# The beginning of a conditioned two-layer transformer kernel: two token tiles ahead of the weights, and bias rows spread by products

## The chip, the cores and the metric

The program runs on the 8 cores of one Trainium2 chip, each core by itself, with no exchange between them. A core has TensorE (PE, matrix products into PSUM), VectorE (DVE), ScalarE (ACT), GpSimd (POOL) and SyncE (SP, here a queue that issues DMAs). Each engine works through its own instructions in order; between engines only semaphores order the work. The metric is the device time in microseconds (us) of the slowest of the 8 cores.

## The reference

A batch of 2 sequences, 2048 tokens, width D = 512, goes through two layers. The first, cut to what matters here:

```
ada = silu(context) @ W_ada + b_ada            # six parts of 512: sh, sc, g of attention and of the MLP
x = rmsnorm(group_x, scale1) * (1 + sc_msa) + sh_msa
qkv = x.reshape(windows of 128) @ W_qkv + b_qkv
q, k = rope(q), rope(k); attn = softmax(q k^T / 8)   # 8 heads of 64, within a window
x = res + g_msa * (attn v @ W_out + b_out)
h = rmsnorm(x, scale2) * (1 + sc_mlp) + sh_mlp
x = res + g_mlp * (gelu(h @ W_ff1 + b_ff1) @ W_ff2 + b_ff2)
```

The second layer has conditioned layer norms (`gamma = w @ Wg.T + bg`, `beta` likewise), attention over all 2048 tokens with 16 heads, and a residual.

## The kernel before

Four cores share a sequence. Each computes the first layer for all its 2048 tokens and the last attention for 512 of them. The phases follow one another: window attention (up to about 330 us), feed-forward (to about 700), the second layer's projection, its attention, the output. The change is in `window_attention`.

It goes through N = 16 tiles (windows) of 128 tokens and through 20 steps, pipelined over four of them: in step s, tile s is prepared (stage 0), tile s-1 is projected to q, k and v, tile s-2 has its scores, softmax and product with v, and tile s-3 its output projection. Stage 0 of a tile t is: its rows are loaded (`xw`, two buffers, t % 2), squared and summed on ScalarE (`sq`), 1/sqrt made on GpSimd (`var`, `rstd`), `normalise` on VectorE (`xn`), `turn` on TensorE (four transpositions to PSUM bank 0), `affine` on ScalarE (scale and shift by column, `hf`), `split_rows` on VectorE (`hh` = rounded, `hl` = remainder). Late in the phase some tiles of the feed-forward are prepared the same way.

Every product with weights is three products of rounded parts (lines 72, 73 and 74: `hi x lo`, `lo x hi`, `hi x hi`), so each 1 MiB chunk of weights is first rounded on ScalarE (`round_hi`, L139) and its remainder formed on VectorE (`rest_lo`, L144; for the first chunk VectorE and GpSimd take one half each, L264).

The conditioning: `silu` of the context is made first. The two urgent parts of W_ada (shift and scale of the attention) are weighed by row on VectorE (L483, L484), summed over partitions by products with ones (L626), and made into the columns that the first `affine` needs (L487 to L490). The six other parts (`PARTS`) are loaded into four staging areas, weighed on GpSimd (`weigh`, L346, L348, L350) in the steps of `WEIGH_AT`, and finished by TensorE and VectorE as eight jobs in the steps of `JOB_AT`, at each step's end. The staging areas are those of the first feed-forward weights, so SP waits for the last job (`job_mm`) in step N-6 = 10 before it loads these.

On each engine the order within a step is written by hand. On TensorE: transpositions of the roped q and k (L672), projection 0, scores (L686), projections 1 and 2, transpositions of the probabilities (L699), `turn` (L660), output projection, product with v (L721), job. On VectorE: remainder of the output rows (L549), first addition of the q, k bias (L558), maximum (L565), second addition (L569), `normalise` (L461), division of the probabilities (L580), rope (L586, L588, L590, L596), `split_rows` (L539, L541), gate and residual (L601, L606), job. On ScalarE: copies (L404), square (L421), exponentials (L427), copies, `affine` (L392). SP issues all loads in one queue; in step s it issues tile s, the store of tile s-4 and the residual rows of tile s-3. Before, the biases b_qkv, b_ada (gate part) and b_out are spread over the 128 partitions by broadcast DMAs (768, 256 and 256 KB).

Of the kernel before, what the change touches and what calls it, by code (L numbers as in the profile page):

```python
# [155 lines left out]
def window_attention(nc, whole, common, dram, x1, mods, cols, ff_first, ff_rows, T):  # L156
# [6 lines left out]
    with ExitStack() as stack:  # L163
# [106 lines left out]
        def sync(sp, beside):  # L270
            def step(s_):
                for t, w in stage0(s_):

# [16 lines left out]

            for s_ in range(STEPS):
                step(s_)
                if s_ == 0:

                    for n, part in enumerate((SH0, SC0)):
                        for half in range(2):
                            at = slice(half * C // 2, (half + 1) * C // 2)
                            sp.dma_start(urgent[n][:, at], part_source(part)[:, at]).then_inc(urgent_loaded[2 * n + half], 16)
                    weights.load(sp, 0)
                if s_ == 1:  # L300
                    weights.load(sp, 1)
                    sp.dma_start(bqkv[:].rearrange("p a b -> p (a b)"), dram["b_qkv0"].partition_broadcast(P)).then_inc(const_loaded, 16)
                    sp.dma_start(cos[:], dram["cos"]).then_inc(const_loaded, 16)
                    sp.dma_start(sin[:], dram["sin"]).then_inc(const_loaded, 16)
                    weights.load(sp, 2)

                    sp.dma_start(gate[:], dram["b_ada"][G0 * D:(G0 + 1) * D].partition_broadcast(P)).then_inc(gate_loaded, 16)
                    sp.dma_start(gbias[:], dram["b_out"].partition_broadcast(P)).then_inc(gate_loaded, 16)
                    sp.dma_start(staged[0][:], part_source(G0)).then_inc(part_loaded[0], 16)
                    weights.load(sp, 3)  # L310
                    for i in range(1, len(staged)):
                        sp.dma_start(staged[i][:], part_source(PARTS[i])).then_inc(part_loaded[i], 16)  # L312
                    sp.dma_start(rows_buf[:].rearrange("o n d -> o (n d)"),
                                 dram["vectors"][ROWS_AT:TURNED_ROWS, :].rearrange("(o r) p -> o (r p)", o=1)).then_inc(row_loaded, 16)
# [20 lines left out]
        def gpsimd(pool):  # L335
# [15 lines left out]

            def step(s_):
                for t, _ in stage0(s_):
                    p = t % 2

                    wait(pool, sq_done, t + 1)
                    pool.tensor_tensor(var[:, p:p + 1], ss[:, p:p + 1], common.eps[:], ALU.add).then_inc(var_done, 1)  # L357
                    wait(pool, var_done, t + 1)
                    pool.tensor_tensor(rstd[:, p:p + 1], var[:, p:p + 1], common.half[:], ALU.pow).then_inc(rstd_done, 1)
# [1702 lines left out]
```

## Time and profile before

| | |
|---|---|
| runs | 1109.9, 1118.6, 1123.33 us; median 1118.6 |
| profiled execution, slowest core (core 5) | span 1112.2 us |
| spans of cores 0 to 7 | 1111.0, 1105.2, 1107.2, 1102.4, 1105.4, 1112.2, 1111.1, 1105.1 |
| busy on core 5 | PE 91%, DVE 62%, ACT 39%, POOL 35% |
| chain that ended last | PE 72%, DVE 11%, DMA 8%, SP's queue 4% |

A row of the timeline gives start, duration, engine and line, operation, out<-in, how many instructions are merged, and in brackets how long the engine stood idle before and what ended the wait. "SPq" and "ACTq" are an engine's issuing of DMAs. Times are from the span's start. An fp32 product of 512 columns shows as two entries.

### The profile page before, as it was taken

How to read it: one execution, taken by the hardware profiler on the slowest of the kernel's cores; microseconds unless marked ns; L12 is line 12 of the kernel's file. 1: busy time of each engine (PE TensorE's matmuls, PEld its weight loads, DVE VectorE, ACT ScalarE, POOL GpSimd, SP SyncE). 2: the span in 40 equal slices, each digit the busy share in tenths (PEclk: the TensorE clock that was granted, in tenths of full speed). 3: DMA queues.
4: the chain of work that ended last, by engine and by line, in shares of the span. 5: the costliest groups of instructions: out<-in, count | busy, mean ns of one | idle time of the engine just before them, and what ended most of it. 6: DMA issues, size and time to landing. Idle time of an engine off the chain costs nothing.

```text
span 1112.2 us, 13363 instructions; the slowest of 8 cores (1102.4 to 1112.2 us)
## 1 busy us (share of the span) xinstructions
PE 1010.2 (91%) x4989; PEld 732.0 (66%) x4989; DVE 690.0 (62%) x941; ACT 430.9 (39%) x1015; POOL 384.3 (35%) x229
## 2 busy tenths in 40 slices
PE   3779999999999999999999999796896999999888
PEld 2557677777877887887887888674674443545343
DVE  4787777787764534243334354664655678787987
ACT  2334334555553412211221222531430565655654
POOL 1553511112101222022022031303101798888873
PEclk9879999999999999999999999986997899999988
DMA  9803101312127201101101311876755907020101
GB/s 251 228 11 115 47 29 58 131 40 75 50 74 210 96 10 48 57 9 48 57 10 48 123 39 51 208 151 158 176 99 133 217 1 180 1 77 1 58 1 38
DMA packets 52828, 94.97 MB, mean 85 GB/s; under 512 B 4550, under 2 KB 13078, under 8 KB 51483
## 3 DMA queue, kind: packets, MB, share of 16 engines
q1 hardware_dynamic: 52524, 94.02, 31.1%
q8 instruction: 39, 0.64, 0.2%
q14 instruction: 25, 0.20, 0.1%
q10 hardware_dynamic: 240, 0.11, 0.1%
HBM read 69.92 MB, written 24.13 MB: 85 GB/s over the span
## 4 chain that ended last, share of the span: by engine, by line
PE 72%; DVE 11%; DMA 8%; SPq 4%; issue 2%; ACT 2%; POOL 0%; DVEq 0%; POOLq 0%; ACTq 0%
PE psum L72 16%; PE psum L74 16%; PE psum L73 16%; PE psum L1663 5%; PE psum L1689 4%; PE psum L1651 4%; DMA k_hl<-qkv_fl 4%; DMA all_kst<-k_hl 3%; DVE l_acc L1606 2%; DVE win_pr L580 2%; PE psum L721 2%; SPq L312 1%; PE psum L699 1%; PE psum L672 1%; PE psum L686 1%
## 5 line engine op out<-in xcount | busy, mean ns | idle before, releaser
L1540 ACT ACTIVATE l_prob<-psum 128x512 f32<-128x512 f32 x256 | 134.9, 602 | 126.3 <-PE psum L1663 119.9
L1517 POOL TENSOR_TENSOR l_acc<-l_acc,l_prob 128x2048 f32<-128x2048 f32 x33 | 155.2, 4703 | 28.5 <-ACT l_prob L1540 25.2
L923 DVE CAST ff_gh<-ff_g 128x512 fp32r<-128x512 f32 x64 | 34.8, 543 | 173.4 <-ACT ff_g L887 170.9
L1558 DVE TENSOR_REDUCE all_mx<-psum 128x1 f32<-128x512 f32 x192 | 119.6, 681 | 35.9 <-PE psum L1651 35.7
L887 ACT ACTIVATE ff_g<-psum,l_cols 128x512 f32<-128x512 f32 x64 | 44.1, 690 | 246.9 <-PE psum L74 246.8
L72 PE MATMUL psum<-win_wqkv_hi,win_hl 128*128 128x512 f32 x192 | 80.8, 421 | 11.0 <-DVE win_hl L541 9.3
L72 PE MATMUL psum<-l_rows_hi,l_w_lo 128*128 128x512 f32 x208 | 82.1, 395 | 0.0
L1663 PE MATMUL psum<-all_qst,all_kst 98*128 98x512 f32 x192 | 77.9, 443 | 4.5 <-ACT l_prob L1540 4.5
L74 PE MATMUL psum<-l_rows_hi,l_w_hi 128*128 128x512 f32 x208 | 81.3, 391 | 0.0
L73 PE MATMUL psum<-l_rows_lo,l_w_hi 128*128 128x512 f32 x208 | 81.1, 390 | 0.0
L73 PE MATMUL psum<-win_wqkv_lo,win_hh 128*128 128x512 f32 x192 | 77.4, 403 | 0.0
L74 PE MATMUL psum<-win_wqkv_hi,win_hh 128*128 128x512 f32 x192 | 77.3, 403 | 0.0
L72 PE MATMUL psum<-ff_w_hi,ff_gl 128*128 128x512 f32 x192 | 75.7, 394 | 0.0
L74 PE MATMUL psum<-ff_w_hi,ff_gh 128*128 128x512 f32 x192 | 74.9, 390 | 0.0
L73 PE MATMUL psum<-ff_w_lo,ff_gh 128*128 128x512 f32 x192 | 74.7, 389 | 0.0
L357 POOL TENSOR_TENSOR win_var<-win_ss,all_eps 128x1 f32<-128x1 f32 x20 | 5.7, 285 | 192.1 <-ACT win_sq L421 192.1
L1247 DVE TENSOR_REDUCE all_mx<-psum 128x1 f32<-128x512 f32 x64 | 43.4, 688 | 45.9 <-PE psum L1308 45.6
L1663 PEld LDWEIGHTS psum<-all_qst,all_kst 98*128 98x128 f32 x192 | 36.7, 199 | 44.2 <-ACT l_prob L1540 29.5
L427 ACT ACTIVATE win_pr<-psum,win_negmax 128x128 f32<-128x128 f32 x128 | 45.0, 381 | 46.8 <-DVE win_negmax L565 46.8
L1651 PE MATMUL psum<-all_kst,all_qst 96*128 96x512 f32 x128 | 55.5, 438 | 2.5 <-DVE all_mx L1558 2.3
L879 POOL TENSOR_TENSOR ff_xo<-ff_xo,ff_xres 128x512 f32<-128x512 f32 x16 | 21.1, 1355 | 100.2 <-DVE ff_xo L974 100.2
L868 POOL TENSOR_TENSOR ff_var<-ff_ss,all_eps 128x1 f32<-128x1 f32 x12 | 5.5, 462 | 141.7 <-ACT ff_xn L908 141.7
(232 smaller groups left out, 2393.4 us busy)
## 6 DMA issues: line engine op xcount, KB each, us to landing
all_kst<-k_hl SPq DMA_DIRECT2D x24, 256.0 KB, 7.4
ff_w_raw<-in_w_ff SPq DMA_DIRECT2D x5, 1024.0 KB, 16.6
win_xw<-in_x SPq DMA_DIRECT2D x16, 256.0 KB, 3.1
win_xres<-in_x SPq DMA_DIRECT2D x16, 256.0 KB, 2.8
x<-win_xo SPq DMA_DIRECT2D x16, 256.0 KB, 2.0
ff_xw<-x SPq DMA_DIRECT2D x16, 256.0 KB, 2.6
ff_xres<-x SPq DMA_DIRECT2D x16, 256.0 KB, 4.6
x<-ff_xo SPq DMA_DIRECT2D x16, 256.0 KB, 2.0
```

Source lines behind the costliest of these rows:

```text
L72: pe.matmul(out, lhs[1], rhs[0], start=start, stop=False)
L73: pe.matmul(out, lhs[0], rhs[1], start=False, stop=False)
L74: return pe.matmul(out, lhs[0], rhs[0], start=False, stop=stop)
L427: e = act.activation(pr[:, h], score(h), ACT.Exp, bias=negmax[:, 4 * (h % 2) + h // 2:4 * (h % 2) + h // 2 + 1], accum_out=sums[:, h:h + 1])
L887: act.activation(g[:, c_ % 2], ps_f[c_ % 2], ACT.Gelu_apprx_tanh, bias=cols[:, COL["b_ff1"] + c_:COL["b_ff1"] + c_ + 1]).then_inc(gelu_don ...
L1247: dve.tensor_reduce(mx[:, n * NB + b:n * NB + b + 1], ps_mx[:, reduced[0] % 2, :], AX.X, ALU.max).then_inc(max_done, 1)
L1517: pool.tensor_tensor(a, first, prob[:, kt % RING], ALU.add).then_inc(pool_done, 1)
L1540: act.activation(prob[:, kt % RING, h], ps_st[:, BANK[HG * kt + h], :], ACT.Exp).then_inc(exp_done, 1)
L1558: dve.tensor_reduce(mx[:, n:n + 1], ps_mx[:, BANK[n], :], AX.X, ALU.max).then_inc(max_done, 1)
L1651: pe.matmul(ps_mx[:, BANK[n], :], qst[item % KBUFS][0:96, h, t * P:(t + 1) * P], kst[item % KBUFS][0:96, h, k * D:(k + 1) * D], start=True ...
L1663: pe.matmul(ps_st[:, BANK[n], :], kst[item % KBUFS][:, h, kt * P:(kt + 1) * P], qst[item % KBUFS][:, h, :], start=True, stop=True).then_in ...
L1689: mm = pe.matmul(ps_o[HD * h:HD * h + HD, :], vt[p][:, kt, HD * h:HD * h + HD], prob[:, kt % RING, h, :], start=kt == 0, stop=kt == KT - 1 ...
```

## The change

Two tiles (`FIRST = 2`) go through stage 0 ahead of the step loop, on every engine. Tiles 2 and 3 are loaded from ScalarE's queue as soon as tiles 0 and 1 are normalised. The three biases are loaded as rows on one partition; TensorE multiplies each of five rows of 512 by a row of ones into five PSUM banks, and ScalarE copies these to `bqkv`, `gate` and `gbias`. The loads ahead of the loop have a new order on SP. The steps of `weigh` and of the jobs from the fourth on, and of the next weights' rounding and remainder, move by one.

```diff
-        ROUND_NEXT, REST_NEXT = {N - 5: 0, N - 4: 1}, {N - 4: 0, N - 3: 1}
+        ROUND_NEXT, REST_NEXT = {N - 4: 0, N - 3: 1}, {N - 3: 0, N - 2: 1}
-        WEIGH_AT = {1 + i: i for i in range(len(PARTS))}
+        WEIGH_AT = {step: i for i, step in enumerate([1, 2, 3, 5, 6, 7])}
-        JOB_AT = {2 + j: j for j in range(len(JOBS))}
+        JOB_AT = {step: j for j, step in enumerate([2, 3, 4, 6, 7, 8, 9, 10])}
+        FIRST = 2
-            return [(t, ORDER[t]) for t in STAGE0.get(s_, [])]
+            return [(t, ORDER[t]) for t in STAGE0.get(s_, []) if t >= FIRST]
...
             def step(s_):
                 for t, w in stage0(s_):
+                    if t < 2 * FIRST:
+                        continue
...
+            for t in range(FIRST):
+                spread_of(t)
+            first_rest(pool, slice(0, C // 2), half_lo)
...
+            for n, to in enumerate([bqkv[:, 0], bqkv[:, 1], bqkv[:, 2], gate[:], gbias[:]]):
+                act.wait_ge(spread_mm, n + 1)
+                act.activation(to, psum[:, SPREAD_BANKS[n], :], ACT.Copy).then_inc(spread_done, 1)
+            for t in range(FIRST):
+                square(t)
+            for t in range(FIRST):
+                affine(t, t)
+                act.wait_ge(xn_done, t + 1)
+                act.dma_start(xw[:, t], dram["x"][(t + FIRST) * P:(t + FIRST + 1) * P, :]).then_inc(x_loaded[t], 16)
+            weights.round_hi(act, 1)
             for s_ in range(STEPS):
                 step(s_)
-                for n in {0: (1, 2), 1: (3,)}.get(s_, ()):
-                    weights.round_hi(act, n)
+                if s_ == 1:
+                    weights.round_hi(act, 2)
+                    weights.round_hi(act, 3)
...
                 if n == 1:
-                    normalise(0)
+                    for t in range(FIRST):
+                        normalise(t)
...
                     dve.tensor_tensor(qk[:, 0:D], ps_mm[:, 0, :], bqkv[:, 0, :], ALU.add).then_inc(qkv_out, 1)
+                    if w1 == 0:
+                        weights.rest_lo(dve, 2)
...
+            for t in range(FIRST):
+                split_rows(t, t)
+            weights.rest_lo(dve, 1)
...
+            def spread():
+
+                pe.wait_ge(const_set, 3)
+                pe.wait_ge(bias_loaded, 48)
+                for n, bias in enumerate(bias_rows):
+                    pe.matmul(psum[:, SPREAD_BANKS[n], :], ones[0:1, :], bias, start=True, stop=True).then_inc(spread_mm, 1)
...
+            spread()
             turn(0)
             urgent_parts()
+            turn(1)
```

SP's queue at the program's beginning (`l_rows` are the urgent parts, `win_wqkv` and `win_wout` the four chunks of weights, `l_w_0` with `in_w_ada` the staged parts). Before:

```order
L280 DMA win_xw<-in_x 128x512
L298 DMA l_rows_raw_hi<-in_w_ada 128x2x512 x2
L298 DMA l_rows_raw<-in_w_ada 128x2x512 x2
L135 DMA win_wqkv_raw<-in_w_qkv 128x4x512
L280 DMA win_xw<-in_x 128x512
L135 DMA win_wqkv_raw<-in_w_qkv 128x4x512
L302 DMA win_bqkv<-in_b_qkv 128x1536
L303 DMA win_cos<-in_cos 128x64
L304 DMA win_sin<-in_sin 128x64
L135 DMA win_wqkv_raw<-in_w_qkv 128x4x512
L307 DMA win_gate<-in_b_ada 128x512
L308 DMA win_gbias<-in_b_out 128x512
```

and of the change:

```order
L298 DMA win_xw<-in_x 128x512
L299 DMA win_rows<-in_b_qkv 1x1536
L300 DMA win_rows<-in_b_ada 1x512
L301 DMA win_rows<-in_b_out 1x512
L302 DMA win_xw<-in_x 128x512
L306 DMA l_rows_raw_hi<-in_w_ada 128x2x512 x2
L306 DMA l_rows_raw<-in_w_ada 128x2x512 x2
L135 DMA win_wqkv_raw<-in_w_qkv 128x4x512
L308 DMA win_cos<-in_cos 128x64
L309 DMA win_sin<-in_sin 128x64
L135 DMA win_wqkv_raw<-in_w_qkv 128x4x512 x2
L135 DMA win_wout_raw<-in_w_out 128x4x512
```

The broadcasts are gone, tile 1 stands ahead of the urgent parts, and the output weights ahead of all staged parts (before, one staged part stood ahead of them).

VectorE, from the columns of scale and shift to the rope of tile 0. Before:

```order
L264 TENSOR_TENSOR win_wqkv_lo<-win_wqkv_raw,win_wqkv_hi 128x1024
L539 CAST win_hh<-win_hf 128x512
L541 TENSOR_TENSOR win_hl<-win_hf,win_hh 128x512
L144 TENSOR_TENSOR win_wqkv_lo<-win_wqkv_raw,win_wqkv_hi 128x2048 x2
L558 TENSOR_TENSOR win_qk<-psum,win_bqkv 128x512
L569 TENSOR_TENSOR win_qk<-psum,win_bqkv 128x512
L461 TENSOR_SCALAR win_xn<-win_xw,win_rstd 128x512
L586 TENSOR_TENSOR win_rot<-win_qk,win_sin 128x16x32
```

and of the change (the semaphores waited for are shown with them):

```order
L563 CAST win_hh<-win_hf 128x512 [waits win_affine_done]
L565 TENSOR_TENSOR win_hl<-win_hf,win_hh 128x512 [waits win_hh_done]
L563 CAST win_hh<-win_hf 128x512 [waits win_affine_done]
L565 TENSOR_TENSOR win_hl<-win_hf,win_hh 128x512 [waits win_hh_done]
L144 TENSOR_TENSOR win_wqkv_lo<-win_wqkv_raw,win_wqkv_hi 128x2048 [waits win_w_hi_done]
L583 TENSOR_TENSOR win_qk<-psum,win_bqkv 128x512 [waits win_spread_done,win_const_loaded,win_qkv_mm]
L144 TENSOR_TENSOR win_wqkv_lo<-win_wqkv_raw,win_wqkv_hi 128x2048 [waits win_w_hi_done]
L596 TENSOR_TENSOR win_qk<-psum,win_bqkv 128x512 [waits win_qkv_mm]
L612 TENSOR_TENSOR win_rot<-win_qk,win_sin 128x16x32 [waits win_qkv_out]
```

The split of tile 1 now stands ahead of the remainder of the second chunk, the remainder of the third between the two additions, and `normalise` of tile 1 is gone from this place.

TensorE around steps 9 to 11 (L641 and L677 are jobs, `win_qkr` marks a step's beginning). Before:

```order
L721 MATMUL psum<-win_prt,win_v 64x128 x8
L641 MATMUL psum<-l0_w1_0_raw_56,win_ones 1x512
L672 MATMUL psum<-all_ident,win_qkr 128x128 x8
...
L721 MATMUL psum<-win_prt,win_v 64x128 x8
L672 MATMUL psum<-all_ident,win_qkr 128x128 x8
```

and of the change:

```order
L757 MATMUL psum<-win_prt,win_v 64x128 x8
L677 MATMUL psum<-l0_w1_0_raw_hi_55,win_ones 1x512
L709 MATMUL psum<-all_ident,win_qkr 128x128 x8
...
L757 MATMUL psum<-win_prt,win_v 64x128 x8
L677 MATMUL psum<-l0_w1_0_raw_56,win_ones 1x512
L709 MATMUL psum<-all_ident,win_qkr 128x128 x8
```

The last job (of `l0_w1_0_raw_56`) moves from the end of step 9 to the end of step 10. SP's queue reads alike in both at this place; of the change:

```order
L287 DMA win_xw<-in_x 128x512 [waits win_xn_done]
L291 DMA x<-win_xo 128x512 [waits win_x1_done]
L296 DMA win_xres<-in_x 128x512 [waits win_x1_done]
L135 DMA l_w_0_raw<-in_w_ff 128x4x512 [waits win_job_mm]
L135 DMA l_w_0_raw<-in_w_ff 128x4x512
L287 DMA win_xw<-in_x 128x512 [waits win_xn_done]
```

The first row loads tile 10, the last one tile 11; between them stand the two loads that wait for the last job.

## Rows read from the trace of the kernel before

**Rows 1.** The page's strip of forty slices: TensorE's granted clock in tenths.

```profile
PEclk9879999999999999999999999986997899999988
```

**Rows 2.** Timeline of core 5, first 30 us: start, duration, instruction, idle time before.

```profile
6.33 0.40 PE L618 MATMUL psum<-all_ident,win_turned 80*128 80x80 f32 x1 [6.33 <-DMA all_ident<-in_ident]
8.28 0.61 POOL L359 TENSOR_TENSOR win_rstd<-win_var,all_half 128x1 f32<-128x1 f32 x1
13.60 2.39 DVE L484 SCALAR_TENSOR_TENSOR l_rows_raw<-l_rows_raw,win_silu 128x512 f32<-128x512 f32 x3
16.04 1.87 PE L626 MATMUL psum<-win_ones,l_rows_raw 128*128 128x1 f32 x8 [1.01 <-DVE l_rows_raw L484]
18.21 0.16 DVE L490 SCALAR_TENSOR_TENSOR l_cols<-l_cols 128x4 f32<-128x4 f32 x1
23.79 0.79 PE L72 MATMUL psum<-win_wqkv_hi,win_hl 128*128 128x512 f32 x1 [5.88 <-DVE win_hl L541]
```

**Rows 3.** Timeline of core 5, 29 to 68 us.

```profile
29.83 2.29 DVE L144 TENSOR_TENSOR win_wqkv_lo<-win_wqkv_raw,win_wqkv_hi 128x2048 fp32r<-128x2048 f32 x1 [3.90 <-ACT win_wqkv_hi L139]
32.04 0.68 DVE L558 TENSOR_TENSOR win_qk<-psum,win_bqkv 128x512 f32<-128x512 f32 x1
33.63 0.68 DVE L586 TENSOR_TENSOR win_rot<-win_qk,win_sin 128x512 f32<-128x512 f32 x1
37.84 1.09 PE L672 MATMUL psum<-all_ident,win_qkr 128*128 128x128 f32 x8 [1.56 <-DVE win_qkr L596]
38.13 3.61 POOL L346 TENSOR_TENSOR l_w_raw_hi<-l_w_raw_hi,win_silu 128x2048 f32<-128x2048 f32 x1 [5.33 <-DMA l_w_raw_hi<-in_w_ada]
52.30 0.63 ACT L421 ACTIVATE win_sq<-win_xw 128x512 f32<-128x512 f32 x1 [7.80 <-DMA win_xw<-in_x]
67.87 1.04 PE L672 MATMUL psum<-all_ident,win_qkr 128*128 128x128 f32 x8
```

**Rows 4.** Timeline of core 4, 34 to 65 us.

```profile
34.66 4.09 DVE L586 TENSOR_TENSOR win_rot<-win_qk,win_sin 128x512 f32<-128x512 f32 x1
34.33 3.87 POOL L346 TENSOR_TENSOR l_w_raw_hi<-l_w_raw_hi,win_silu 128x2048 f32<-128x2048 f32 x1 [0.50 <-DMA l_w_raw_hi<-in_w_ada]
45.50 1.97 PE L672 MATMUL psum<-all_ident,win_qkr 128*128 128x128 f32 x8 [8.19 <-DVE win_qkr L596]
49.65 0.63 ACT L421 ACTIVATE win_sq<-win_xw 128x512 f32<-128x512 f32 x1 [1.55 <-DMA win_xw<-in_x]
64.23 1.09 PE L672 MATMUL psum<-all_ident,win_qkr 128*128 128x128 f32 x8 [0.58 <-DVE win_qkr L596]
```

**Rows 5.** Timeline of core 5: single operations of which the prediction takes a duration.

```profile
19.17 1.49 ACT L392 ACTIVATE win_hf<-psum,l_cols 128x128 f32<-128x128 f32 x4
21.50 1.91 ACT L139 ACTIVATE win_wqkv_hi<-win_wqkv_raw 128x2048 fp32r<-128x2048 f32 x1 [0.84 <-DMA win_wqkv_raw<-in_w_qkv]
66.04 1.99 PE L641 MATMUL psum<-l_w_raw_hi,win_ones 128*128 128x512 f32 x2
128.54 1.02 PE L641 MATMUL psum<-l_w_raw,win_ones 128*1 128x512 f32 x2
```

**Rows 6.** Core 5, steps 10 to 12; the landing row is tile 11, issued at 203.07.

```profile
202.02 1.00 SPq L135 DMA_DIRECT2D l_w_raw<-in_w_ff  x2
...
DMA to landing us min/median/max: 9.4/9.4/9.4
216.56 1.09 PE L672 MATMUL psum<-all_ident,win_qkr 128*128 128x128 f32 x8
218.70 0.65 ACT L421 ACTIVATE win_sq<-win_xw 128x512 f32<-128x512 f32 x1
222.86 0.37 ACT L427 ACTIVATE win_pr<-psum,win_negmax 128x128 f32<-128x128 f32 x1 [1.62 <-DVE win_negmax L565]
227.22 1.04 PE L699 MATMUL psum<-all_ident,win_pr 128*128 128x128 f32 x8
232.41 1.09 PE L672 MATMUL psum<-all_ident,win_qkr 128*128 128x128 f32 x8
```

More of the change, by code:

```diff
@@ new lines, in sync @@
+            sp.dma_start(xw[:, 1], dram["x"][P:2 * P, :]).then_inc(x_loaded[1], 16)
+            for n, part in enumerate((SH0, SC0)):
+                for half in range(2):
+                    at = slice(half * C // 2, (half + 1) * C // 2)
+                    sp.dma_start(urgent[n][:, at], part_source(part)[:, at]).then_inc(urgent_loaded[2 * n + half], 16)
+            weights.load(sp, 0)
+            sp.dma_start(cos[:], dram["cos"]).then_inc(const_loaded, 16)
+            sp.dma_start(sin[:], dram["sin"]).then_inc(const_loaded, 16)
@@ L291, in sync @@
+            for n in (1, 2, 3):
+                weights.load(sp, n)
+            for i in range(len(staged)):
+                sp.dma_start(staged[i][:], part_source(PARTS[i])).then_inc(part_loaded[i], 16)
+            sp.wait_ge(spread_mm, len(bias_rows))
+            sp.dma_start(rows_buf[:].rearrange("o n d -> o (n d)"),
+                         dram["vectors"][ROWS_AT:TURNED_ROWS, :].rearrange("(o r) p -> o (r p)", o=1)).then_inc(row_loaded, 16)
             for s_ in range(STEPS):
                 step(s_)
[L293 to L314, printed above, removed]
@@ L350, in weigh, with spread_of @@
                 pool.tensor_tensor(t[:, 0], t[:, 0], t[:, 1], ALU.add).then_inc(weighed, 1)
+            def spread_of(t):
+                p = t % 2
+                wait(pool, sq_done, t + 1)
+                pool.tensor_tensor(var[:, p:p + 1], ss[:, p:p + 1], common.eps[:], ALU.add).then_inc(var_done, 1)
+                wait(pool, var_done, t + 1)
+                pool.tensor_tensor(rstd[:, p:p + 1], var[:, p:p + 1], common.half[:], ALU.pow).then_inc(rstd_done, 1)
             def step(s_):
                 for t, _ in stage0(s_):
[L354 to L359, printed above, removed]
+                    spread_of(t)
                 w, p, k = back(s_, 3)
@@ L379, in scalar, with square @@
             act.activation(sig[:], cols[:, COL["cond"]:COL["cond"] + C], ACT.Exp, scale=-1.0).then_inc(sig_done, 1)
+            def square(t):
+                p0 = t % 2
+                wait(act, x_loaded[p0], 16 * (t // 2 + 1))
+                wait(act, sq_done, t)
+                wait(act, var_done, t - 1)
+                act.activation(sq[:], xw[:, p0], ACT.Square, scale=D ** -0.5, accum_out=ss[:, p0:p0 + 1]).then_inc(sq_done, 1)
             def affine(t, w0):
```

34 lines of the change are left out of this document (18 added, 16 removed).

## The prediction

> **What bounds the kernel now.** I read the strip of forty slices first. TensorE is busy at nine tenths or more nearly everywhere; its granted clock sinks in the second and third slice [rows 1]. So the middle of the kernel moves as one block, and a change of the beginning is worth what it does to the moment at which that block starts. I then read the timeline of the first 70 us, by engine, for the slowest core (core 5) and for core 4, which ends 6.8 us earlier. I mark time by the eight transpositions of the roped q and k (L672): they open each step on TensorE. T2, T3, T11 and T12 are their starts in steps 2, 3, 11 and 12.
>
> On core 5 the first projection starts at 23.79, T2 is 37.84 and T3 67.87 [rows 2, 3]. Step 2 thus takes 30 us, where core 4 needs 18.7 [rows 4]. Its square waited 7.80 us for token tile 2, which SP had queued behind all weights; it came at 52.30 [rows 3]. From T3 to T11 core 5 takes 148.7 us, step 11 takes 15.85 [rows 3, 6].
>
> **The beginning, step by step.** The chain to the first projection now begins with five fp32 products on TensorE. The same shape took 1.99 us at the lower clock level and 1.02 at the higher, for its two entries [rows 5]; five lie between 5.1 and 10.0 us. TensorE comes out of idleness, so I take two slow and three fast: 7.0. They start when L618 ends, 6.7 [rows 2], and end at about 14. ScalarE copies each behind its product; no such copy stands in the rows, the square of the same shape takes 0.65 [rows 6], so the last adds 0.7. Two squares at 0.8 (L421 with its accumulator read) give 16.3. Then rstd of tile 1 on GpSimd (0.61 for its second operation, 1.05 with the first and the hand-overs), its normalisation 0.5, then VectorE's weighing of the second urgent part, 0.5 plus 2.39, to 20.75 [rows 2]. Before, it ended at 15.99 and the last small addition (L490) at 18.37, which is 2.4 later. So scale and shift are made at 23.2, 4.8 late. The affine step (1.49 [rows 5]), cast and remainder (about 0.65 each, like the 0.68 of L586) give the first projection at 26.0. That is only 2.2 late, since before ScalarE was rounding w0 in between.
>
> Tile 1 now follows at once: affine 1.5, an issue of 0.5 (half of 1.00 for two [rows 6]), rounding of w1 1.91 [rows 5], its remainder 2.29 [rows 3], an addition 0.65, w2's remainder 2.2, an addition 0.65: the rope begins at 35.6. Before it began at 33.63 and ended 4.2 later, at 37.84 [rows 3]. Free of trouble T2 would be 39.8.
>
> It isn't free. In [rows 4] core 4 shows what happens when GpSimd's weighing (L346, 34.33) runs under the rope: L586 takes 4.09 instead of 0.68 us, and the rope ends 10.8 us after it began. What releases L346 is the load of the first staged part. Before, 7.8 MiB were queued up to its end, 1.25 of them the broadcasts; now 7.6, and two tiles on the other queue. It came at 34.33 on core 4 and 38.13 on core 5 [rows 3, 4]; I expect it between. With the rope starting at 35.6, T2 is 39.8 at best (no overlap), 46.4 at worst (35.6 + 10.8), and I take 45. What is better than on core 5 is what follows: tile 1 is ready, and tiles 2 and 3 left 20 us earlier. Core 4's step 2 is the model: 18.7 us, 1.55 of them a wait of its square for tile 2 [rows 4]. I take 18. **T3 = 63.0** (61.4 to 65.1), against 67.87: 4.9 gained.
>
> Tiles 2 and 3 are issued at about 25 and 28, and the square needs the first at T2 + 2.6. A tile with nothing ahead of it in its queue squares without a wait at 218.70 [rows 6], so I count them as hidden; that the loads of SP's queue share the way with them is a rival below. They cost ScalarE two issues.
>
> The removed broadcasts bring w2 and the staged parts sooner. L558 stood behind the remainder of w2, to 32.1 [rows 3], and w2 behind the broadcast; in the chain above w2 is wanted at 29.8 on ScalarE, when w1 is rounded, so this gain is spent on the later start. The copies that replace the broadcasts end at 14.7, and their first reader is the addition at 32: cover 17 us.
>
> **The middle.** Six parts are weighed as before, and four of the steps 3 to 10 have one, as before (3, 5, 6, 7 for 3, 4, 5, 6). The jobs move by one step from the fourth on. I keep 148.7: T11 = 211.7. If an overlap falls otherwise it is a microsecond either way.
>
> **Step 11, where it is given back.** Job 7, the last, moves from the end of step 9 to the end of step 10. SP waits for it before the two 1 MiB loads of w1 and w2, and token tile 11 is queued behind them. Before, this wait ended a step early: loads at 202.02, the tile 1 us later, landed after 9.4 [rows 6], so at 212.5, 6.2 us before its square at 218.70. Now the loads go at T11 + 0.1, the tile at T11 + 1.2, and it lands at T11 + 10.6. The square was at T11 + 2.1; it and the eight exponentials behind it on ScalarE (T11 + 6.3 before) are held. They start at 10.6 + 0.8 = 11.4, 5.1 late. TensorE transposed the probabilities at T11 + 10.7 without a wait and had about 0.4 of slack: stall 4.7. After it TensorE begins slow (0.79 for the first product after the 5.88 us wait at 23.79 [rows 2]); for some 2 us of work I add 0.8. Step 11 is then 15.85 + 5.5 = 21.3 us. Bounds: 0 if the tile came in 3 us, 7 if the clock stays low for longer. The moves of the next weights' rounding and remainder (11 to 14) exchange one step for the next and cost nothing net: VectorE's 2.29 us lie beside 12 products each.
>
> **Sum:** 211.7 + 21.3 = 233.0 for T12, before 232.41: **+0.6 us**. Behind it all is the block. On core 5 that makes 1112.8 against 1112.2 (the profiled execution). That execution lies between the runs shown (1109.9, 1118.6, 1123.33). By the median it would be 1119.2; the middle of the four readings is 1115.4. I put the forecast between both, 1116.
>
> **Rivals.**
> - *The tile of step 11 isn't late* (faster, -5 us): if it lands within 6 us of T11 the square meets the exponentials' old start, and the 4.9 of the beginning stay: 1107.3 by the profile, 1110 to 1113 as measured. For it: other cores could have quicker loads. Against: 2 MiB lie in front of it, in one queue.
> - *The beginning gains more* (-10 or so): weighing late, rope free, T3 at 60, and step 11 short. 1102 by the profile. Against: GpSimd's weighings 0 and 1 (7 to 8 us each) must both end before step 2's end.
> - *The spread is late* (slower, +6): everything of the beginning waits for five products. If the three short rows land at 12 us, behind tile 0 and against the weights' traffic, or all products run at the lower level, the scale is made 5 us later, T2 near 50, T3 near 68; with the stall of step 11 the total is 1118. It decides from about 11 us of landing on. Against: the two loads ahead of L618 were there at 6.33 [rows 2].
> - *Tiles 2 and 3 come with the last loads* (slower, +3): sharing the way with some 8 MiB, tile 2 would come about when it did on core 4, whose square began at 49.65 [rows 4]. Mine is due at 47.6, so T3 and the total are 2 later: 1115 by the profile. For it: on core 5 a tile behind loads came at 52.30 [rows 3]. Against: these two are in a queue by themselves. The Trainium skill ("DMA: Bandwidth & Descriptors", Issuing engines are not separate DMA queues) says that DMAs of different engines run on the same sixteen engines and interleave, and that a second issuer saves only issue time; by that rule the move of the tiles buys little. No row before has a tile on ScalarE's queue.
> - *The change isn't felt at all*: the slowest core sets the time, and core 4 had T3 at 64.23 already, with 1105.4 at the end. It would then lose the whole stall: up to 4 us longer, and cores draw together.
>
> **How the numbers follow.** Gain and loss cancel: 0.56. Step 11's tile in time: 0.17. More gained: 0.07. Late spread: 0.11. Tiles 2 and 3 late: 0.05. The cores drawn together with the stall alone: 0.04. The likeliest is 1116 to 1119 by itself; runs of before spread by 6 us either way of their middle, and the rivals reach from -10 to +6. Range 1106 to 1125. About 1% (11 us) is what a measurement of this kernel can tell from no change. Only the second rival with a part of the first comes there on the fast side, 0.12; on the slow side the third with the clock against it, 0.07; within 1%, 0.81.
>
> **What would show it.** Five products L654 in 5 to 10 us from 6.7; first projection near 26; a rope with instructions of 3 to 4 us under L346's successor; T3 near 63 on all cores, with no wait for tile 2; two loads of w_ff just behind the step 11 transpositions; the square of step 11 waiting for a DMA some 8 us, and T12 - T11 near 21. It is wrong if the first projection is past 30, if T3 is below 60, or if step 11 takes 16.

## The result, and the profile after

| | before | after |
|---|---|---|
| median, runs timed side by side | 1115.6 us (20 runs) | 1121.6 us (20 runs) |
| ratio after/before | | 1.0048, 95% interval 1.0029 to 1.0066 |
| profiled execution, slowest core | 1112.2 us (core 5) | 1122.4 us (core 7) |
| spans of cores 0 to 7, after | | 1111.7, 1102.6, 1115.6, 1121.2, 1106.6, 1111.2, 1115.3, 1122.4 |

The change costs 0.5%, about 5.4 us. I had forecast a gain and a loss that cancel, 1116. One of the 20 runs of the change (1156.1 us, one die at a lower clock) is in the median and left out of the ratio. The table has the two profiled executions: the start of the eight opening transpositions of steps 2, 3, 11, 12 and 17 (L672 before, L709 after), as the mean of eight cores:

| | T2 | T3 | T11 | T12 | T17 | from T17 to the end |
|---|---|---|---|---|---|---|
| before | 41.6 | 65.7 (64.2 to 67.9) | 214.9 | 230.7 | 313.3 | 794.2 |
| after | 45.3 | 62.8 (61.9 to 64.5) | 212.2 | 234.5 | 318.0 | 795.3 |

So the beginning gives 2.9 us, T3 to T11 takes 0.2 back, step 11 takes 6.5 (22.4 against 15.8), the steps 12 to 16 take 0.9, and the rest 1.2: 5.9 us in the mean span. The page's strip of the granted clock, which answers to [rows 1]: the 7 of the third slice is gone, and there are a new 8 in the fifth and one in the ninth (224 to 253 us), behind the stall of step 11.

```profile
PEclk9899899989999999999999999997797799999988
```

The beginning, timeline of core 7, which answers to [rows 2]:

```profile
4.72 8.87 PE L654 MATMUL psum<-win_rows,win_ones 1*128 1x512 f32 x10 [0.30 <-DMA win_rows<-in_b_out]
13.62 0.60 ACT L454 ACTIVATE win_gbias<-psum 128x512 f32<-128x512 f32 x1 [1.11 <-PE psum L654]
14.92 0.63 ACT L396 ACTIVATE win_sq<-win_xw 128x512 f32<-128x512 f32 x1
17.68 2.39 DVE L508 SCALAR_TENSOR_TENSOR l_rows_raw<-l_rows_raw,win_silu 128x512 f32<-128x512 f32 x3
22.29 0.45 DVE L514 SCALAR_TENSOR_TENSOR l_cols<-l_cols 128x4 f32<-128x4 f32 x1
25.52 0.80 PE L72 MATMUL psum<-win_wqkv_hi,win_hl 128*128 128x512 f32 x1
```

All five products run at the slow price, 8.87 us for ten entries (the first record of a granted clock is at about 30 us, so here only the durations tell the level), but they start 2 us sooner than I had them, since the rows had landed by 4.7. The last copy is at 13.62, the columns are ready at 22.7, the first projection starts at 25.52. The same core from there to T3, which answers to [rows 3, 4]:

```profile
34.36 3.60 POOL L351 TENSOR_TENSOR l_w_raw_hi<-l_w_raw_hi,win_silu 128x2048 f32<-128x2048 f32 x1 [11.64 <-DMA l_w_raw_hi<-in_w_ada]
35.09 3.42 DVE L612 TENSOR_TENSOR win_rot<-win_qk,win_sin 128x512 f32<-128x512 f32 x1
45.25 1.97 PE L709 MATMUL psum<-all_ident,win_qkr 128*128 128x128 f32 x8 [8.12 <-DVE win_qkr L622]
47.75 0.62 ACT L396 ACTIVATE win_sq<-win_xw 128x512 f32<-128x512 f32 x1
49.32 3.60 POOL L351 TENSOR_TENSOR l_w_raw<-l_w_raw,win_silu 128x2048 f32<-128x2048 f32 x1
56.19 0.86 DVE L484 TENSOR_SCALAR win_xn<-win_xw,win_rstd 128x512 f32<-128x512 f32 x1
62.80 1.09 PE L709 MATMUL psum<-all_ident,win_qkr 128*128 128x128 f32 x8 [0.57 <-DVE win_qkr L622]
```

The first weighing (L351) falls on the rope (L612: 3.42 us instead of 0.68), T2 is 45.25, the square of tile 2 has no DMA wait, and T3 is 62.80. Step 11, which answers to [rows 6]:

```profile
212.91 1.02 PE L677 MATMUL psum<-l_w_raw,win_ones 128*1 128x512 f32 x2
213.87 1.09 PE L709 MATMUL psum<-all_ident,win_qkr 128*128 128x128 f32 x8
213.97 0.93 SPq L135 DMA_DIRECT2D l_w_raw<-in_w_ff  x2
214.94 0.50 SPq L287 DMA_DIRECT2D win_xw<-in_x  x1
225.45 0.63 ACT L396 ACTIVATE win_sq<-win_xw 128x512 f32<-128x512 f32 x1 [9.32 <-DMA win_xw<-in_x]
229.45 1.97 PE L736 MATMUL psum<-all_ident,win_pr 128*128 128x128 f32 x8 [4.78 <-DVE win_pr L606]
237.11 1.09 PE L709 MATMUL psum<-all_ident,win_qkr 128*128 128x128 f32 x8
```

The job's product (L677) ends, the two loads go, the tile behind them is issued at 214.94, and its square waits 9.32 us for it. Two windows of the same core: busy time of PE, PEld, DVE, ACT and POOL, then granted clock, DMA share and GB/s. In the first TensorE is busy for 1.22 us of 6. In the second it is busy throughout but at 0.62 of the clock, most of it at the lower of its two levels (1.2 GHz). There a product of the chain takes 0.43 us (from 232.27 on) and not 0.23:

```profile
224.00:230.00 6.00, 1.22 (x6) 0.74 (x5) 2.83 (x5) 3.51 (x18) 1.97 (x3) 0.81 0.44 169
230.00:236.00 6.00, 6.00 (x23) 4.89 (x21) 5.30 (x8) 2.70 (x6) 0.00 (x0) 0.62 0.01 3
```

And the chain of waits of core 7 through that place:

```profile
212.99 0.96 PE psum L677 x2
213.97 0.38 SPq L135
214.39 0.51 SPq L135
214.94 10.49 DMA win_xw<-in_x
225.45 0.73 ACT win_sq L396 x2
...
234.40 0.37 PE psum L74
234.77 0.23 PE psum L72
```

The last two rows are the return to the higher level, 5 us after TensorE had work again.

### The profile page after: what moved, and what is told of

It is laid out like the page before. It is cut to its first block, busy times and chain, and to the rows that moved or that the text cites. A ratio compares the mean times of both kernels' runs of the same rounds, so it can differ in the third digit from the quotient of the medians.

```text
span 1122.4 us, 13393 instructions; the slowest of 8 cores (1102.6 to 1122.4 us)
## 1 busy us (share of the span) xinstructions
PE 1021.3 (91%) x4999; PEld 736.8 (66%) x4999; DVE 686.6 (61%) x941; ACT 434.2 (39%) x1020; POOL 379.4 (34%) x229
## 4 chain that ended last, share of the span: by engine, by line
PE 71%; DVE 12%; DMA 9%; issue 4%; ACT 2%; SPq 1%; POOL 0%; DVEq 0%; POOLq 0%
PE psum L72 16%; PE psum L73 16%; PE psum L74 16%; PE psum L1701 5%; PE psum L1727 4%; PE psum L1689 4%; DMA k_hl<-qkv_fl 4%; DMA all_kst<-k_hl 3%; DVE win_pr L606 1%; PE psum L709 1%; PE psum L757 1%; PE psum L723 1%; PE psum L736 1%; PE psum L1706 1%; PE psum L1346 1%
## 5 line engine op out<-in xcount | busy, mean ns | idle before, releaser
L1555 POOL TENSOR_TENSOR l_acc<-l_acc,l_prob 128x2048 f32<-128x2048 f32 x33 | 156.0, 4728 | 29.4 <-ACT l_prob L1578 26.3
L1596 DVE TENSOR_REDUCE all_mx<-psum 128x1 f32<-128x512 f32 x192 | 119.5, 681 | 35.9 <-PE psum L1689 35.8
## 6 DMA issues: line engine op xcount, KB each, us to landing
ff_w_raw<-in_w_ff SPq DMA_DIRECT2D x5, 1024.0 KB, 15.6
```

What stands on the lines that cost most here:

```text
L1555: pool.tensor_tensor(a, first, prob[:, kt % RING], ALU.add).then_inc(pool_done, 1)
L1596: dve.tensor_reduce(mx[:, n:n + 1], ps_mx[:, BANK[n], :], AX.X, ALU.max).then_inc(max_done, 1)
```

## The experiments

The runs e1 to e4, e5 to e7 with c_after, f1 to f3, and g1 to g3 were each made on one chip, with runs of the kernel before among them. "Old tables" means the changed kernel with the three lines of tables as they were. Of the times behind a ratio I also give the mean span of the cores, since it doesn't hang on which core of eight happens to be the last. In some executions pairs of cores ran for about 160 us at a granted clock of 0.81 (last section); "undisturbed" cores are the others.

**Step 11: the tile ahead of the weights (e1).**

```diff
-                if s_ == N - 6:
+                if s_ == N - 5:
                     sp.wait_ge(job_mm, len(JOBS))
                     for n in range(2):
                         next_weights.load(sp, n)
```

> The change, with one edit: SP issues token tile 11 (and the store and residual rows of step 11) ahead of its wait for the last job and the two 1 MiB loads of the next weights. Theory 1 (the changed kernel loses its time in step 11, where tile 11 stands behind 2 MiB): step 11 shrinks from 20.7 to 24.1 us on the eight cores to about 16, the square waits for no DMA, and the total falls by 5 to 8 us, to 0.997 to 1.000 of the kernel before. Rival (step 11's long time is the loads' traffic itself or the job on TensorE, whatever SP's order): step 11 stays above 19 us, the total within 2 us of the changed kernel's. Rival 2 (the beginning is what costs): the total stays above 1.003.

Measured on core 6:

```profile
212.65 1.09 PE L709 MATMUL psum<-all_ident,win_qkr 128*128 128x128 f32 x8
213.94 1.00 SPq L135 DMA_DIRECT2D l_w_raw<-in_w_ff  x2
214.79 0.64 ACT L396 ACTIVATE win_sq<-win_xw 128x512 f32<-128x512 f32 x1
223.29 1.04 PE L736 MATMUL psum<-all_ident,win_pr 128*128 128x128 f32 x8
```

The loads leave as late as in the changed kernel, but nothing of the step is queued behind them: the square has no wait, the probabilities are transposed 10.6 us after the step's start, and step 11 takes 15.8 to 15.9 us on all eight cores. The wait was the queue, as the chain said. Still the ratio was 1.0105 (1.0082 to 1.0128), and the expected total was missed. In the profile cores 0 to 5 ran at 0.81; on cores 6 and 7 T12 was 227.9 and T17 311.3. That isn't the whole of it: the undisturbed cores of its executions had a mean span of 1110.0 us, those of the kernel before beside it 1104.1. So e1 shows the stall gone from step 11, and no gain in the time.

**The tables apart from the beginning (e2, f1, e3, e4).** e2 and f1 are one kernel, the new beginning with the old tables; e3 is the kernel before with the new tables; e4 is the new beginning with only the rounding and remainder of the next weights moved.

```diff
-        WEIGH_AT = {step: i for i, step in enumerate([1, 2, 3, 5, 6, 7])}
+        WEIGH_AT = {1 + i: i for i in range(len(PARTS))}
-        JOB_AT = {step: j for j, step in enumerate([2, 3, 4, 6, 7, 8, 9, 10])}
+        JOB_AT = {2 + j: j for j in range(len(JOBS))}
-        ROUND_NEXT, REST_NEXT = {N - 4: 0, N - 3: 1}, {N - 3: 0, N - 2: 1}
+        ROUND_NEXT, REST_NEXT = {N - 5: 0, N - 4: 1}, {N - 4: 0, N - 3: 1}
```

> The change with the old tables of steps: weighings in 1 to 6, jobs in 2 to 9, rounding of the next weights in 11 and 12, remainders in 12 and 13. All of the new beginning stays. Theory 1: the new beginning by itself is a gain of some 3 us in the start of step 3 (mean of the cores 62.8 against 65.7), step 11 takes 15.9 again, steps 12 to 15 take 66.8; total 0.996 to 0.999 of the kernel before. Rival (the beginning costs too, what the start of step 3 gains is lost in steps 3 to 10): total at or above 1.001.

> The kernel before, with only the moved steps of weighings, jobs, rounding and remainders. Theory 1: step 11 takes 20 to 24 us instead of 15.85, step 14 18.2 instead of 16.4, the rest is the same; total 1.006 to 1.008 of the kernel before (7 us slower). Rival (the stall needs the new beginning): step 11 at 16, total 1.000 to 1.002.

> The change with weighings and jobs in the old steps, but rounding and remainders of the next weights in the new ones (12, 13 and 13, 14). Against the kernel with all old steps it tells what the later remainder costs. Theory 1: step 14 takes 18.2 us and steps 12 to 15 together 0.9 to 1.5 us more than with the old steps; step 11 takes 15.9 or a little less (no rounding in it). Rival (the remainder is free wherever it stands, and step 14 was long in the changed kernel for what step 11 left behind): step 14 at 16.5 as before.

> The same kernel as e2 (new beginning, old tables of steps), once more, on one chip with the two below. If the long stretch at a granted clock of 0.81 on pairs of cores belongs to this beginning as it is, at least one pair shows it in every execution (core clocks of 0.93 to 0.943), on this chip too, and the ratio is 1.007 to 1.010. If it belonged to the chip of e2, no pair does, and the ratio is 0.996 to 0.999: T12 is 2.7 us before that of the kernel before, as on the undisturbed cores of e2.

| | T3 | T11 | T12 | T17 | ratio (95%) |
|---|---|---|---|---|---|
| e3, all cores | 64.6 | 214.3 | 235.7 | 319.2 | 1.0063 (1.0021 to 1.0105) |
| e2, undisturbed cores 4 to 7 | 62.7 | 212.1 | 228.0 | 310.6 | 1.0095 (1.0075 to 1.0115) |
| f1, six undisturbed cores | 62.3 | 212.2 | 228.0 | 310.8 | 1.0016 (0.9988 to 1.0044) |
| e4, six undisturbed cores | 63.2 | 212.3 | 228.2 | 311.7 | 1.0078 (1.0053 to 1.0102) |

e3 holds the whole loss without the new beginning: step 11 takes 21.5 us, step 14 18.2. This is its place on core 0, where the square waits for the DMA again:

```profile
211.45 0.93 SPq L135 DMA_DIRECT2D l_w_raw<-in_w_ff  x2
220.54 0.63 ACT L421 ACTIVATE win_sq<-win_xw 128x512 f32<-128x512 f32 x1 [6.92 <-DMA win_xw<-in_x]
224.54 0.66 PE L699 MATMUL psum<-all_ident,win_pr 128*128 128x128 f32 x4 [2.39 <-DVE win_pr L580]
```

e2 and f1 hold the gain without the loss: T12 2.7 us ahead of the first profile of the kernel before, T17 2.5 to 2.7 (1.4 to 1.5 and 1.3 to 1.5 ahead of the second, g1 below). That isn't seen in their times: 1.0016 in f1, where the mean span of the undisturbed cores was 1106.6 against 1104.4 us before. e2's 1.0095 missed its forecast (0.996 to 0.999), with a pair at 0.81 in every execution. e4 puts a price on the moved rounding and remainder alone: step 14 takes 18.2 instead of 16.4 us and step 12 0.9 less, so T17 is 0.9 later than in f1. In the changed kernel's step 14 (core 7) the second remainder stands ahead of the maximum on VectorE, so the exponentials and the transpositions behind them come late:

```profile
275.69 2.28 DVE L144 TENSOR_TENSOR l_w_lo<-l_w_raw,l_w_hi 128x2048 fp32r<-128x2048 f32 x1
277.89 1.22 DVE L592 TENSOR_REDUCE win_negmax<-psum 128x8 f32<-128x1024 f32 x1
281.65 0.66 PE L736 MATMUL psum<-all_ident,win_pr 128*128 128x128 f32 x4 [0.76 <-DVE win_pr L606]
283.05 0.66 PE L736 MATMUL psum<-all_ident,win_pr 128*128 128x128 f32 x4 [0.74 <-DVE win_pr L606]
```

**Both kernels once more, side by side (g1, g2).** Was the one profile of the kernel before a late one?

> The kernel before, unchanged, with a profile of its own on the chip of the two below: a second account of where its cores stand at T3, T11 and T17. The one profile of it has T3 65.7 as a mean of its cores (64.2 to 67.9) and T17 313.3, and 794 us behind T17. If that profile stands for the kernel: T3 65 to 66, T17 312 to 314. If it was a late one (tile 2 behind all loads): T3 64 to 65, T17 310 to 312, and the new beginning gains only 1 to 2 us.

> The changed kernel, unchanged, beside the kernel before on one chip. Theory 1: T3 62 to 63, step 11 21 to 23 us, step 14 18.2, T17 318 on cores without a long stretch at a granted clock of 0.81, and 3 to 6 us more than the kernel before in all. If pairs at 0.81 from about 54 to 211 us show here too, they cost an affected core about 8 us more and the ratio is 1.01, if none does 1.005.

g1 had T3 64.4 (61.6 to 66.1), T11 213.6, T12 229.5, T17 312.1. g2's undisturbed cores 2, 3, 6 and 7 had T3 62.6, T11 212.6, T12 234.5, T17 318.0; the last two are to the tenth those of the first profile of the changed kernel. So the beginning gains 1.8 to 2.9 us at T3, and the first profile of before stood 1.2 us late at T17. All four executions of the changed kernel had a pair at 0.81 here, and g2 has no ratio of its own.

**What bounds T3 (e5, f2, f3, g3).** e5: GpSimd waits for the rope. f2: that and tiles 2 and 3 on SP. f3: tiles on SP, weighings in steps 2 to 7. g3: the kernel before with the weighings in steps 2 to 7.

```diff
+                if s_ == 1:
+                    wait(pool, rope_done, 1)
                 if s_ in WEIGH_AT:
                     weigh(WEIGH_AT[s_])
```

```diff
-        WEIGH_AT = {1 + i: i for i in range(len(PARTS))}
+        WEIGH_AT = {2 + i: i for i in range(len(PARTS))}
```

> The changed beginning with the old tables of steps (as e2), and GpSimd waits for the rope of tile 0 before it weighs the first staged part. Theory 1 (the weighing slows the rope, and the two weighings must end before step 2 does, so they bound T3): T2 40 to 41 instead of 45, T3 still 62 to 64, step 11 15.8. Rival (T2 alone sets T3): T2 40, T3 58 and the total 5 us below e2 on undisturbed cores. If a loaded first 50 us is what lowers the granted clock of pairs of cores afterwards, their number may change; no forecast of it.

> e5 and e6 together: GpSimd waits for the rope of tile 0 before its first weighing, and tiles 2 and 3 are issued by SP behind all loads; old tables of steps. Theory 1 (the two weighings of the first staged parts bound T3): T2 40, T3 62 to 64, T17 310, ratio 0.996 to 1.0. Rival (both edits add up): T3 60 or earlier. For the granted clock: no pair at 0.81 if the pause of TensorE that ends step 2 (about 6 us at 50 to 56 in e5) is what matters; some pairs if only the queue of the tiles does.

> As e6 (new beginning, tiles 2 and 3 on SP, old tables of jobs and of the next weights), but the weighings stand in steps 2 to 7 and not 1 to 6: one each step, and none ahead of step 2. Theory 1 (two weighings bound T3, and each step with one takes 20.6 us where one without takes 16.7): T2 40, T3 57 to 59, then five steps of 20 to 21, T8 161 to 163, T12 226 to 228, about 1 us better than e6 in all, ratio 0.995 to 0.999. Rival (T3 is bound by the loads of the parts or by step 2's own chain): T3 61 or later, and the total 3 to 4 us above e6.

> The kernel before with nothing changed but the steps of the weighings: 2 to 7 and not 1 to 6. Theory 1 (in the old beginning, too, the weighings bound step 2, and the rope of tile 0 is slowed by the first): T2 38, step 2 18 to 24 depending on when tile 2 lands behind the loads (49 to 52), so T3 60 to 62, step 7 4 us longer, T12 229 to 231 against 230.7, ratio 0.997 to 1.0. Rival (the whole gain seen with weighings from step 2 on needs tiles 1 and 2 prepared early): T3 64 or later and ratio 1.001 to 1.004.

e5 took T2 from 45 to 39.9 and left T3 at 63.5; f2 had 39.7 and 63.4, and the ratios were 0.9993 (0.9965 to 1.0021) and 1.0027 (0.9986 to 1.0069). So T3 didn't hang on the rope in these kernels. Core 0 of e5 shows what did:

```profile
38.96 5.58 POOL L351 TENSOR_TENSOR l_w_raw_hi<-l_w_raw_hi,win_silu 128x2048 f32<-128x2048 f32 x1 [16.77 <-DVE win_qkr L624]
48.61 0.55 POOL L363 TENSOR_TENSOR win_rstd<-win_var,all_half 128x1 f32<-128x1 f32 x1
49.13 3.60 POOL L351 TENSOR_TENSOR l_w_raw<-l_w_raw,win_silu 128x2048 f32<-128x2048 f32 x1
49.20 3.81 DVE L486 TENSOR_SCALAR win_xn<-win_xw,win_rstd 128x512 f32<-128x512 f32 x1 [1.54 <-POOL win_rstd L363]
53.13 2.62 DVE L608 TENSOR_TENSOR win_pr<-win_pr,win_rsum 128x512 f32<-128x512 f32 x1
```

The rstd of tile 2 is queued behind the first weighing on GpSimd, and `normalise` starts 0.07 us after the second weighing and ends 0.3 after that one's first operation: 3.81 us instead of 0.48; the division of the probabilities behind it takes 2.62 instead of 0.69. The Trainium skill ("SBUF — State Buffer", Who interferes with whom) says that VectorE and GpSimd share a pair of memory ports, that the one which issues first holds it for its whole instruction, and that the other, if it needs it, is blocked until then; the ends of these rows agree.

f3 has no weighing ahead of step 2: T2 39.6, **T3 57.4**, then five steps of 20.2 to 20.8, T12 224.9, T17 307.5, the earliest of all. On its core 4 the rstd of tile 2 (43.00 to 43.55) stands ahead of the first weighing, and T3 is 56.56:

```profile
43.52 3.60 POOL L349 TENSOR_TENSOR l_w_raw_hi<-l_w_raw_hi,win_silu 128x2048 f32<-128x2048 f32 x1
56.56 1.09 PE L705 MATMUL psum<-all_ident,win_qkr 128*128 128x128 f32 x8 [0.58 <-DVE win_qkr L618]
```

Its ratio is 0.9996 (0.9964 to 1.0029), the mean span of its undisturbed cores 1103.3 against 1104.4. It can't be told from the kernel before. That it beats the changed kernel (1.0048) is likely and not shown, since the two did not run on one chip. g3 missed my forecast, and settled the rest: in the old beginning the same edit left T3 at 64.5 (T2 38.0), because tile 2 waits for its load whatever GpSimd does, 7.2 to 7.9 us on all eight cores. Core 0:

```profile
50.19 0.63 ACT L421 ACTIVATE win_sq<-win_xw 128x512 f32<-128x512 f32 x1 [7.80 <-DMA win_xw<-in_x]
51.77 3.60 POOL L346 TENSOR_TENSOR l_w_raw_hi<-l_w_raw_hi,win_silu 128x2048 f32<-128x2048 f32 x1
```

Step 7 then pays for the sixth weighing, T17 is 316.0 and the ratio 1.0045 (1.0017 to 1.0072). In the old beginning the loads bind T3 once the weighings are out of the way; in the new one the weighings bind it.

**What the parts of the beginning do (e6, e7).** Both have the old tables. e6: tiles 2 and 3 on SP behind all loads. e7: broadcast DMAs in place of the products.

```diff
                 affine(t, t)
-                act.wait_ge(xn_done, t + 1)
-                act.dma_start(xw[:, t], dram["x"][(t + FIRST) * P:(t + FIRST + 1) * P, :]).then_inc(x_loaded[t], 16)
```

> As e2, but tiles 2 and 3 are issued by SP behind all loads of the beginning, as before the change, and not by ScalarE. Theory 1 (a tile behind the loads comes when they are through, and this set T3 of the slower cores): the square of tile 2 waits for the DMA 1 to 5 us on most cores, T3 64 to 66 (e2: 62.6). Rival (the move of the tiles buys nothing, since all queues share the same way): T3 62 to 63 as in e2 and no wait of the square over 1 us.

> As e2, but the five products and copies are gone and the biases are spread by broadcast DMAs as before the change, at their old places among the loads. Theory 1 (the five products hold up scale and shift by about 5 us, the broadcasts hold up the third chunk and the staged parts by about as much): the first projection at 22 to 24 instead of 25.5, first weighing on GpSimd 2 to 4 us later than 34.4, T3 62 to 64. Rival (the broadcasts are what the beginning waited for): T3 65 or later.

| mean of 8 cores | first weighing starts | tile 2 waited for | T2 | T3 | T17 | ratio (95%) |
|---|---|---|---|---|---|---|
| kernel before (two profiles) | 36.2, 35.8 | 0.3 to 8.6 us | 41.6, 41.2 | 65.7, 64.4 | 313.3, 312.1 | |
| changed kernel | 34.1 | no | 45.3 | 62.8 | 318.0 | 1.0048 |
| e6 | 31.3 | no | 44.5 | 61.9 | 309.8 | 0.9992 (0.9949 to 1.0036) |
| e7 | 40.0 | no | 39.2 | 63.0 | 309.6 | 1.0000 (0.9975 to 1.0025) |

e6 refutes my ground for moving the tiles: behind all loads they still came in time (issued from 28.28 on, square at 46.18 without a wait on core 0), and the first weighing starts at 31.3, where it starts at 33.1 to 34.1 in the seven profiles with the tiles on ScalarE's queue and nothing else changed ahead of step 2 (33.6 in c_after, on the chip of e6). The Trainium skill ("DMA: Bandwidth & Descriptors", Issuing engines are not separate DMA queues), which the prediction named, says that all issuers share the same sixteen DMA engines. These starts agree, with the opposite sign to my rival: the two tiles on ScalarE's queue pushed back what SP had queued. e7 shows where the gain of the loads comes from: with the broadcasts the first weighing starts at 40.0, six microseconds later than with the products (33.6 in c_after). Three windows from 26 to 32 us: the kernel before (core 5), e7 (core 0), the changed kernel (core 7); the last two numbers are DMA share and GB/s:

```profile
26.00:32.00 6.00, 5.04 (x20) 3.67 (x18) 2.17 (x1) 2.52 (x3) 1.51 (x1) 1.00 0.89 126
```

```profile
26.00:32.00 6.00, 5.34 (x17) 3.92 (x17) 5.10 (x5) 3.58 (x2) 0.00 (x0) 1.00 0.69 114
```

```profile
26.00:32.00 6.00, 5.26 (x15) 3.83 (x15) 4.22 (x5) 6.00 (x7) 0.00 (x0) 1.00 1.00 325
```

With broadcasts 95 to 282 GB/s move in this window on the sixteen cores of the two profiles, in the changed kernel 307 to 339. It is the time in which two of the broadcasts land: `gate` and `gbias` at 29.4 and 33.1 on core 5 before, at 30.5 and 34.2 on core 0 of e7. I read that as the price of the broadcasts, which take more of the way than their 1.25 MiB. That they cost the load path some 6 us is shown by e7; why they move so slowly is not. In e7 the late load even helps the rope, which on most cores is over when the weighing starts (T2 39.2), and T3 comes out the same.

## Why the prediction was wrong

- **The base of the gain: wrong.** "T3 = 63.0 against 67.87: 4.9 gained." T3 was 62.8. But 67.87 was the latest of eight cores; their mean was 65.7 and, in a second execution, 64.4. I took core 5 as the base because its span was the longest. A core's span is T17 plus a later part that differs more between cores (in g1 the longest span, 1114.1, was that of core 6 with T3 at 63.3, while core 4 with 66.1 had 1109.3). Taken on the mean the gain at T3 is 1.8 to 2.9 us.
- **The spread: its end right, by two errors that cancel, which is luck.** 7.0 us forecast, 8.87 measured; start 6.7 forecast, 4.7 measured. Columns at 23.2 forecast, 22.7 measured; first projection 26.0 against 25.5. Of my bounds, the one with all products at the lower price was near the truth.
- **T2 and T3: right in size, T3 not in its path.** 45 against 45.3; 63.0 against 62.8; the weighing under the rope is in the rows. But I added 18 us to T2, as if T3 followed it. With the rope freed T2 came 5 us sooner and T3 didn't (e5, f2); the two weighings set it, as e5's rows and f3 show.
- **Tiles 2 and 3: hidden, as said,** but they would have been hidden on SP too (e6).
- **T3 to T11: 148.7 forecast, 149.4 measured.**
- **Step 11: mechanism right, one term too small.** Loads at T11 + 0.1, tile at T11 + 1.1, its square 10.5 us later (9.4 forecast), the probabilities' transposition at T11 + 15.6 instead of 10.7, a stall of 4.9: near the forecast. The clock was the miss: I gave it 0.8 us. From the transposition of the probabilities to T12 core 7 took 7.7 us, core 5 before 5.2 [rows 6], so the lower level cost 2.5. The step took 23.2 on core 7 and 22.4 in the mean, not 21.3.
- **Steps 12 to 16: wrong.** "Exchange one step for the next and cost nothing net." The step to which the second remainder moved, 14, had no slack on VectorE: 0.9 us (e4, e3).
- **The broadcasts: priced by their bytes alone.** I counted 7.8 MiB against 7.6 up to the first staged part and expected it between 34.33 and 38.13. It came at 34.1 in the mean (36.2 before). e7 puts the price of the broadcasts at some 6 us, the net gain is 2.1. The new order of the loads and the two tiles on ScalarE's queue lie between; how much each took was not measured apart.
- **"Behind it all is the block": wrong.** From T17 to the first transposition of `qkv_xn`, at the start of the second layer's projection (about 705 us), all sixteen profiles take 387.5 to 388.0 us in the mean of their cores, so up to there the block moves as one. Behind it lies a stretch, about 725 to 857 us, that doesn't: see below.

In sum I had +0.6. With the mean as the base (2.9, or 1.8 by g1) and 6.5 for step 11 and 0.9 for steps 12 to 16, it is +4.5 to +5.6; measured +5.4. This agreement takes the gain at T3 as kept to the end, which f1 and f3 don't bear out, so it is no proof of the single terms. The firmest is the price of the moved tables: they alone cost 0.6% in e3, and on the chip of c_after the undisturbed cores had a mean span of 1109.4 us with them and 1104.2 to 1105.7 with the old ones (e5 to e7). My last rival, the loss without the gain, at "up to 4 us" with a chance of 0.04, came nearest. I had described it and priced it too low: four of the eight cores stood at 64.2 to 64.4 before.

What stays open is why the gain of 2.5 us at T17 in f1 isn't in its time, and why f3, 4.6 us ahead of g1 at T17, gains only 1.1 in the mean span. The part behind T17 was 799.3 us in f3 and 795.5 in g1; nothing in it was changed. The traces show where the difference lies. From the first product of keys and queries (`all_kst`, `all_qst`) to the first transposition of the maxima (`all_m`) in the second layer, f3 takes 134.7 us in the mean of its cores, g1 131.2 and the first profile of the kernel before 130.7; what follows takes 253.7 to 255.1 in all sixteen profiles, whose means for the stretch itself lie between 125.6 and 134.7. Within f3 it runs from 125 to 139 us by core. Core 4 of f3, and core 4 of g1:

```profile
717.90:857.00 139.10, 106.20 (x418) 82.95 (x418) 75.90 (x127) 35.73 (x71) 15.33 (x20) 0.85 0.67 138
```

```profile
723.60:855.90 132.30, 105.86 (x419) 82.65 (x419) 75.62 (x126) 35.74 (x71) 15.47 (x20) 0.85 0.68 146
```

f3's core enters 5.7 us sooner and leaves 1.1 later, TensorE being busy for the same 106 us. By the profile TensorE stands idle there for the loads of the keys above all (`all_kst<-k_hl`), 28.4 us in f3 and 22.7 in g1. What makes these loads come later was not tested, and one profile of a kernel can't tell an effect of the beginning from chance.

## What to carry to other kernels

Credit a gain against the mean of the cores and not against the slowest one, and look in the stages behind it for one that waits for loads and could swallow it. A stall in the common middle is paid by all cores. When a job that releases large loads is moved a step later, look at what is queued behind these loads and put the small urgent tile ahead (e1: 22.4 to 15.8 us in that step, though not yet in its time). And before an early stage is made faster, ask what bounds its end when the first bound is gone: here the weighings stood right behind the loads (e5, f3, g3).

## What the hardware showed unexpectedly

A third granted level, 0.81, held for about 160 us by two neighbouring cores together (0 and 1, 2 and 3, and so on), from 53 to 56 us on and until 215 to 217 (in f1 from 89 to 248). The changed kernel was run again on another chip for it:

> The changed kernel as it is, on one chip with the three below. Without the stall of step 11 (e1, e2, e4) pairs of cores ran at a granted clock of 0.81 from about 54 to 211 us, the changed kernel's own profile showed none. Theory A (the new beginning brings it, and the stall, which comes later than its onset, has nothing to do with it): here too at least one pair shows 0.81 in that stretch in some executions, the ratio to the kernel before is 1.005 to 1.010. Theory B (it belongs to the tables of steps that differ): all cores at 0.95 to 0.966 on average, ratio 1.005. In both T3 about 63, step 11 about 22 us, step 14 about 18.

Core 1 of that run, beside core 1 of the kernel before (g1), windows of 60 and 12 us:

```profile
60.00:120.00 60.00, 57.97 (x316) 46.63 (x317) 41.76 (x60) 24.58 (x85) 20.50 (x15) 0.81 0.23 62
210.00:222.00 12.00, 12.00 (x66) 9.30 (x65) 9.72 (x16) 5.39 (x22) 0.00 (x0) 0.91 0.01 2
```

```profile
60.00:120.00 60.00, 52.35 (x306) 40.52 (x304) 44.29 (x58) 22.74 (x80) 27.77 (x18) 0.94 0.22 62
```

In c_after all eight cores of the profiled execution had it, and four in each of the others; T11 was 221.0 instead of 212.2 and the ratio 1.0102 (1.0057 to 1.0147). A step without a weighing takes 19.2 us there instead of 16.8. An affected core's span was 1117.5 us in the mean, an undisturbed one's 1109.4. The changed kernel showed it in every execution on two chips and in none of its 20 on the chip of the result; e1, e2 and e4 showed it in every execution, the kernel of e2 (as f1) on another chip in 2 of 12. Beside c_after, on its chip, e5 and e7 had it in 2 of 20 executions, e6 in 4 of 11, the kernel before in none of 25. It starts before anything of step 11, so the stall has no part in it, as theory A said. The kernels that had it always share the new beginning as a whole. In them TensorE pauses for some 7 us ahead of T2 at 45, and then works on, where in e5, e7 and f2 it pauses again inside step 2. But the new beginning isn't needed for it: on the chip of g1 and g2 the kernel before has a pair with a mean clock of 0.934 to 0.943, which is what affected cores have, in 5 of the 26 executions that its times rest on, and f2 and f3 have one in 3 of 12 each. What causes it was not tested, nor why the chips differ.

The Trainium skill ("TensorE: Matmul & The Clock Gate", Seeing it yourself) describes a limiter that takes a whole die to 13/16 of the clock once three of its cores run dense products. The level agrees with 0.81. The rest does not: in g2 cores 0, 1, 4 and 5 were at it and 2, 3, 6 and 7, on the same two dies and with the same work, were not, and it ended by itself at about 216 us while the products went on.
